# State-space stage: both power factors doubled on VectorE, low columns made once, rows read back per chunk

## The diff under test

- GpSimd has no work in this stage. VectorE makes the last three doublings (m = 8, 16, 32) of both `q` and `v`, in one sequence of 24 instructions a chunk: four multiplications, then four sums.
- The first 8 columns of `v` (powers 0 to 7) and of `q` are made once for all 128 channels, in `v0` and `q0`, ahead of the chunks.
- ScalarE copies a chunk's low columns from there into `vb` and `qb` (`copy_low`), for chunks 0 and 1 when the tables are there, for chunk ch + 2 after the copy of chunk ch's product.
- SP reads rows back chunk by chunk (`load_rows`): after the store of chunk ch it issues 16 DMAs for chunk ch - 1, each of 16 partitions (the chunk's channels) by 512 values; the last two chunks' 32 DMAs follow the last store. The stage ends when all 128 have landed, and attention neither loads nor waits for tiles.
- VectorE's first instruction waits for the three parameter loads alone; `ssm_c` is waited for ahead of `q0`.
- All loops over chunks are written out.

```diff
+    LOW = 8
+        v0 = sb("ssm_v_low", [128, 2, NI, LOW])
+        q0 = sb("ssm_q_low", [128, 2, NI, NCH])
+        tl = sb("ssm_t_low", [128, 2, 2, NI, NCH])
...
-            sp.dma_start(cri[:], T["c_ri"]).then_inc(in_ready, 16)
+            sp.dma_start(cri[:], T["c_ri"]).then_inc(c_ready, 16)
...
+            hs = T["hs"].rearrange("(p a c) i b -> p c i a b", p=2, c=NCH)
+            def load_rows(ch):
+                sp.wait_ge(k_stored[ch % 2], 16 * (ch // 2 + 1))
+                i0 = ch * IC
+                for p in range(2):
+                    for c in range(NCH):
+                        dst = H[i0:i0 + IC, 2 * c + p, :].rearrange("i (a b) -> i a b", b=LB)
+                        sp.dma_start(dst, hs[p, c, i0:i0 + IC]).then_inc(h_loaded, 16)
+            for ch in range(CHUNKS):
+                sp.wait_ge(prod_taken, ch + 1)
+                sp.dma_start(T["hs"][:, ch * IC:(ch + 1) * IC, :], kb[ch % 2][:]).then_inc(k_stored[ch % 2], 16)
+                if ch >= 1:
+                    load_rows(ch - 1)
+            load_rows(CHUNKS - 1)
+            sp.wait_ge(h_loaded, 16 * 2 * NCH * CHUNKS)
...
+            def copy_low(ch):
+                n, i0 = ch % 2, ch * IC
+                if ch >= 2:
+                    act.wait_ge(prod_ready, ch - 1)
+                nc.scalar.copy(vb[n][:, :, :, 0:LOW], v0[:, :, i0:i0 + IC, :]).then_inc(low_copied, 1)
+                nc.scalar.copy(qb[n][:, :, :, 0:NCH], q0[:, :, i0:i0 + IC, :]).then_inc(low_copied, 1)
+            act.wait_ge(low_ready, 2)
+            copy_low(0)
+            copy_low(1)
+            for ch in range(CHUNKS):
+                n = ch % 2
+                act.wait_ge(prod_ready, ch + 1)
+                if ch >= 2:
+                    act.wait_ge(k_stored[n], 16 * (ch // 2))
+                nc.scalar.copy(kb[n][:], ps[n][:]).then_inc(prod_taken, 1)
+                if ch + 2 < CHUNKS:
+                    copy_low(ch + 2)
...
-            dve.wait_ge(in_ready, 64)
+            dve.wait_ge(in_ready, 48)
...
+            dve.wait_ge(c_ready, 16)
+            for r in range(2):
+                gg = ng[:, r, :].unsqueeze(1).unsqueeze(3).to_broadcast([128, 2, NI, NCH])
+                last = V.tensor_tensor(tl[:, r], c, gg, ALU.mult)
+            done(last)
+            V.tensor_tensor(q0[:, 0], tl[:, 1, 1], tl[:, 0, 0], ALU.subtract)
+            done(V.tensor_tensor(q0[:, 1], tl[:, 0, 1], tl[:, 1, 0], ALU.add))
+            V.memset(v0[:, 0, :, 0:1], 1.0)
+            V.memset(v0[:, 1, :, 0:1], 0.0)
+            for k in range(3):
+                last = V.tensor_copy(v0[:, :, :, 1 << k:(1 << k) + 1], z[:, k].unsqueeze(3))
+            done(last)
+            for k in range(1, 3):
+                m = 1 << k
+                old = v0[:, :, :, 1:m]
...
+            dve.sem_inc(low_ready, 2)
+            for ch in range(CHUNKS):
+                n, i0 = ch % 2, ch * IC
+                v, q = vb[n], qb[n]
+                dve.wait_ge(low_copied, 2 * ch + 2)
+                for k in range(3):
+                    m = LOW << k
                     for r in range(2):
+                        zz = z[:, 6 + k, r, i0:i0 + IC].unsqueeze(1).unsqueeze(3).to_broadcast([128, 2, IC, m])
+                        V.tensor_tensor(tq[:, r, :, :, 0:m], q[:, :, :, 0:m], zz, ALU.mult)
+                    for r in range(2):
+                        zz = z[:, 3 + k, r, i0:i0 + IC].unsqueeze(1).unsqueeze(3).to_broadcast([128, 2, IC, m])
+                        last = V.tensor_tensor(tv[:, r, :, :, 0:m], v[:, :, :, 0:m], zz, ALU.mult)
+                    done(last)
+                    V.tensor_tensor(q[:, 0, :, m:2 * m], tq[:, 0, 0, :, 0:m], tq[:, 1, 1, :, 0:m], ALU.add)
+                    V.tensor_tensor(q[:, 1, :, m:2 * m], tq[:, 0, 1, :, 0:m], tq[:, 1, 0, :, 0:m], ALU.subtract)
+                    V.tensor_tensor(v[:, 0, :, m:2 * m], tv[:, 0, 0, :, 0:m], tv[:, 1, 1, :, 0:m], ALU.subtract)
+                    done(V.tensor_tensor(v[:, 1, :, m:2 * m], tv[:, 0, 1, :, 0:m], tv[:, 1, 0, :, 0:m], ALU.add))
+                dve.sem_inc(powers_ready, 1)
...
-        @block.gpsimd
-        def _(pool):
...
-            @block.sync
-            def _(sp):
-                for t in range(2 * NCH):
...
-                        dve.wait_ge(tile_ready, k + 2)
```

More of the change, by code:

```diff
@@ L50, in exponential, with ssm_stage @@
     done(V.scalar_tensor_tensor(out=out, in0=k, scalar=1.0, in1=scale.bitcast(mybir.dt.float32), op0=ALU.add, op1=ALU.mult))
-def ssm_stage(nc, T, preload):
+def ssm_stage(nc, T, H, preload):
     f32 = mybir.dt.float32
     ALU = mybir.AluOpType
-    ACT = mybir.ActivationFunctionType
     NI = 128
@@ L81, in ssm_stage @@
         tq = sb("ssm_tq", [128, 2, 2, IC, AC // 2])
-        tc = sb("ssm_tc", [128, 2, 2, IC, NCH])
         kb = [sb(f"ssm_k{n}", [128, IC, LB]) for n in range(2)]
@@ L85, in ssm_stage @@
         in_ready = sem("ssm_in_ready")
+        c_ready = sem("ssm_c_ready")
         preloaded = sem("ssm_preloaded")
         dve_step = sem("ssm_dve_step")
[L88 to L95, removed]
+        low_ready, low_copied = sem("ssm_low_ready"), sem("ssm_low_copied")
+        powers_ready, prod_ready, prod_taken = sem("ssm_powers_ready"), sem("ssm_prod_ready"), sem("ssm_prod_taken")
         k_stored = [sem(f"ssm_k_stored{n}") for n in range(2)]
-        z_steps = []
+        h_loaded = sem("ssm_h_loaded")
         block = ctx.enter_context(nc.Block())
@@ L175, in _ @@
                 done(V.tensor_tensor(z[:, k + 1, 0, :], w(0), w(1), ALU.subtract))
[L176 to L185, removed]
-                    for r in range(2):
[L187 to L212, removed]
@@ new lines, in _ @@
+            c = cri[:].rearrange("p r (i c) -> p r i c", c=NCH)
+            dve.wait_ge(c_ready, 16)
[6 more added lines that the diff above has]
+            V.memset(v0[:, 0, :, 0:1], 1.0)
@@ new lines, in _ @@
+            V.memset(v0[:, 1, :, 0:1], 0.0)
[6 more added lines that the diff above has]
+                for r in range(2):
+                    zz = z[:, k, r, :].unsqueeze(1).unsqueeze(3).to_broadcast([128, 2, NI, m - 1])
+                    last = V.tensor_tensor(tl[:, r, :, :, 0:m - 1], old, zz, ALU.mult)
+                done(last)
+                V.tensor_tensor(v0[:, 0, :, m + 1:2 * m], tl[:, 0, 0, :, 0:m - 1], tl[:, 1, 1, :, 0:m - 1], ALU.subtract)
+                done(V.tensor_tensor(v0[:, 1, :, m + 1:2 * m], tl[:, 0, 1, :, 0:m - 1], tl[:, 1, 0, :, 0:m - 1], ALU.add))
@@ L241, in _ @@
         @block.tensor
         def _(pe):
[L243 to L262, removed]
+            for ch in range(CHUNKS):
+                n = ch % 2
+                pe.wait_ge(powers_ready, ch + 1)
+                if ch >= 2:
+                    pe.wait_ge(prod_taken, ch - 1)
+                for i in range(IC):
+                    for p in range(2):
+                        h = slice(64 * p, 64 * p + 64)
+                        for r in range(2):
+                            last = nc.tensor.matmul(ps[n][h, i, :], qb[n][h, r, i, :], vb[n][h, r, i, :],
+                                                    start=(r == 0), stop=(r == 1))
+                last.then_inc(prod_ready, 1)
@@ L380, in attention_stage @@
         stats, aggr = sem("stats"), sem("aggr")
-        load = [sem(f"load{k}") for k in range(4)]
-        tile_ready = sem("tile_ready")
         cls_step = sem("cls_step")
@@ L392, in attention_stage @@
         with nc.Block() as block:
-            @block.sync
-            def _(sp):
-                for t in range(2 * NCH):
-                    c, p = t // 2, t % 2
-                    src = T["hs"].rearrange("(p a c) i b -> p c i a b", p=2, c=NCH)[p, c]
-                    dst = H[:, t, :].rearrange("i (a b) -> i a b", b=src.shape[2])
-                    if t >= 4:
-                        sp.wait_ge(load[t % 4], 16 * (t // 4))
-                        sp.sem_inc(tile_ready, 1)
-                    sp.dma_start(dst, src).then_inc(load[t % 4], 16)
-                for n in range(4):
-                    sp.wait_ge(load[n], 16 * NCH // 2)
-                    sp.sem_inc(tile_ready, 1)
             @block.tensor
@@ L1607, in build @@
                 inputs, loads = attention_inputs(nc, inputs_ctx, T, H)
-                ssm_stage(nc, T, loads)
+                ssm_stage(nc, T, H, loads)
                 attention_stage(nc, T, H, inputs)
```

## The computation

```
dt  = exp(log_dt)                                   # 256 channels h
dtA = (-exp(inv_A_real) + 1j * A_imag) * dt[:, None]          # [h, n], n = 64 states
Ct  = B[None] * C / (1 - dtA / 2) * dt[:, None]               # [c, h, n], c = 8 sequences
dA  = (1 + dtA / 2) / (1 - dtA / 2)
V   = exp(log(dA)[:, :, None] * arange(512))                  # dA to the powers 0..511
K   = 2 * einsum('chn,hnl->chl', Ct, V).real                  # [8, 256, 512]: the tokens
h   = concat([cls_tok, K], axis=1)                  # 8 sequences of 257 rows of 512
h   = h + attention(layernorm(h))
h   = h + experts(layernorm(h))
```

## Where the time went without the edit

| | us |
|---|---|
| median of 3 executions | 1471.15 (1470.2 to 1471.45) |
| span of the profiled execution | 1469.6 |
| state-space stage, until attention's first instruction | 207.9 |
| preparation of attention, until the first tile's statistics | 207.9 to 229.1 |

### Profiler output for the unedited kernel

One profiled execution on the slowest core, in us unless ns is written; L12 is line 12 of the kernel. 1 busy time (PEld: TensorE's weight loads), 2 busy tenths in 40 slices (PEclk: granted clock), 3 DMA queues, 4 the chain that ended last, 5 costly groups with the idle time before them and its releaser, 6 DMA issues. The chain is left out here.

```text
span 1469.6 us, 23445 instructions
## 1 busy us (share of the span) xinstructions
PE 1083.5 (74%) x5648; PEld 667.0 (45%) x5649; DVE 663.3 (45%) x1489; ACT 356.2 (24%) x1015; POOL 505.5 (34%) x680
## 2 busy tenths in 40 slices
PE   0222337888877888858898498988988888999880
PEld 0222325767756776744344244434444444444430
DVE  7999953554444456444986432222222222222220
ACT  0000023544534455423100021212111212122210
POOL 1566542212202202100008534445344444444431
PEclk9766557999998999988999699999999999999986
DMA  3000042000000000010041247656675776556755
GB/s 141 15 29 29 14 97 47 2 1 1 1 3 2 1 1 2 2 37 30 0 180 43 97 103 204 138 151 153 166 187 134 210 206 159 152 124 136 198 152 150
DMA packets 50356, 128.48 MB, mean 87 GB/s; under 512 B 21784, under 2 KB 22808, under 8 KB 45424
## 3 DMA queue, kind: packets, MB, share of 16 engines
q0 software_dynamic: 19216, 46.82, 16.2%
q1 hardware_dynamic: 31072, 80.84, 16.0%
HBM read 173.99 MB, written 39.65 MB: 145 GB/s over the span
## 5 line engine op out<-in xcount | busy, mean ns | idle before, releaser
L1444 PE MATMUL ex_gu<-ex_wt,ex_xT 128*128 x680 | 348.5, 638 | 20.1 <-issue 19.8
L1564 POOL DMA_INDIRECT acc_rows<-ex_ys,ex_sidx x84 | 134.9, 1606 | 270.0 <-DMA acc_rows<-ex_ys,ex_sidx 103.6
L1444 PEld LDWEIGHTS ex_gu<-ex_wt,ex_xT 128*128 128x128 f32 x680 | 124.0, 203 | 122.5 <-issue 122.2
L257 PE MATMUL ssm_ps<-ssm_v,ssm_q 64*64 64x64 f32 x1024 | 48.5, 281 | 154.5 <-DVE ssm_v L210 154.5
L1481 PE MATMUL ex_y<-ex_wt,ex_actT 128*128 x336 | 157.9, 592 | 0.0
L1522 DVE TENSOR_SCALAR ex_gc<-ex_gu 128x256 f32<-128x256 f32 x84 | 35.7, 425 | 218.2 <-PE ex_gu L1444 217.6
L611 ACT ACTIVATE at_pg<-at_S,at_nmax 128x129 f32<-128x129 f32 (+1 forms) x256 | 104.8, 423 | 71.8 <-DVE at_nmax L743 65.2
L1503 ACT ACTIVATE ex_ys<-ex_y,ex_share 128x512 f32<-128x512 f32 x84 | 57.7, 687 | 262.1 <-PE ex_y L1481 240.5
L1526 DVE TENSOR_TENSOR ex_act<-ex_sil,ex_uc 128x256 f32<-128x256 f32 x84 | 36.1, 429 | 184.1 <-ACT ex_sil L1497 184.1
L257 PEld LDWEIGHTS ssm_ps<-ssm_v,ssm_q 64*64 64x64 f32 x1024 | 47.6, 190 | 154.9 <-issue 154.9
L743 DVE TENSOR_REDUCE at_nmax<-at_S 128x1 f32<-128x129 f32 (+1 forms) x256 | 81.9, 354 | 78.2 <-PE at_S L475 73.0
(11 more groups left out here) (293 smaller groups left out, 1997.2 us busy)
## 6 DMA issues: line engine op xcount, KB each, us to landing
ex_wt<-in_wexp_dram SPq DMA_DIRECT2D x85, 1536.0 KB
x_rows<-rt_xa SPq DMA_DIRECT2D x16, 272.0 KB
ssm_rows<-ssm_k SPq DMA_DIRECT2D x8, 512.0 KB, 2.6
H<-ssm_rows SPq DMA_DIRECT2D x16, 256.0 KB, 4.7
acc_rows<-H SPq DMA_DIRECT2D x16, 256.0 KB
out_dram<-acc_rows SPq DMA_DIRECT2D x8, 512.0 KB
at_watt<-in_watt_dram SPq DMA_DIRECT2D x1, 1536.0 KB, 8.6
ex_xg<-x_rows,ex_gidx POOLq DMA_INDIRECT x89, 3.7
```

The lines of the kernel that those rows point to most:

```text
L257: last = nc.tensor.matmul(ps[n][h, i, :], qb[n][h, r, i, :], vb[n][h, r, i, :], start=(r == 0), stop=(r == 1))
L1444: last = M(gu[n % 2][:], xT[n % 2][:, kc, :], wt[:, bass.ds(base + kc * 2 * FF, 2 * FF)], start=(kc == 0), stop=(kc == KC - 1))
L1564: P.indirect_dma_start(T["acc"], bass.IndirectOffsetOnAxis(ap=sidx[n % 2][:], axis=0), ys[n % 2][:], None, compute_op=ALU.add).then_inc(sc ...
```

## Forecast, written ahead of the run

VectorE, slowed by GpSimd working beside it, was taken to set the pace. Terms of -56.0 + 12.8 + 0.9 - 3.4 - 0.4 + 15.9 - 0.7 gave -30.9 us, so 1440 us, range 1434 to 1454.

## Measured

The edit saved 2.5% of the run time.

The changed kernel takes 1434.43 us (four executions, 1430.97 to 1439.16) against 1471.3 before: ratio 0.9747, 95% interval 0.972 to 0.9774. A second round of four gave 1434.27, ratio 0.9741 (0.9711 to 0.9771). The forecast was 1440 with a range of 1434 to 1454: the measured time lies at its fast edge.

A forecast was written before the change was run, and what follows sets the result against it.

The forecast's parts named there:

- attention's wait: At attention's first statistics: VectorE's 0.72 us wait for the first tile goes, 0.7 us less.
- SP's queue: At the stage's end: 31 reads at 0.50 us issue behind the last copy, attention starts 19.7 behind it, 15.9 us more.
- A chunk on VectorE: Chunk loop: without GpSimd's hindrance 14.0 us a chunk, 112 for eight in place of 168, 56.0 less.
- Low tables and ScalarE's hop: Ahead of the chunks: making the tables once costs 12.8 us more, chunk 0's wait for ScalarE's copies 0.9 more.
- First wait: Stage start: VectorE no longer waits for ssm_c and starts at 4.4 in place of 7.80, 3.4 us less.
- Product and last copy: After VectorE's last chunk: both stay as before, the copy ending 7.47 us later, at 158.0.
- Slower reads: Rival, SP's row reads: slower than 0.55 us but hidden in the loop up to 0.85, kernel up to 1451; chance 0.24.
- the quarter of 220: First rival's rate for reads into 16 partitions: 0.60 us for 32 KB, kernel 1443 us; the rival's chance 0.24.
- an eighth: Rival, SP's reads: at an eighth of 220 GB/s, 1.2 us each, their queue becomes the bound, kernel 1495; chance 0.09.
- the shapes and not GpSimd: Rival, VectorE's chunks: slow multiplications belong to the 8-column doubling, 20.9 us a chunk, kernel 1495; chance 0.03.

The follow-up runs named there:

- wait_for_c: The changed kernel with VectorE's first instruction waiting for ssm_c again, as before: 1434.30 us.
- late_reads: The changed kernel with the last two chunks' 32 reads moved into attention's block, beside its preparation: 1417.26 us.
- reads_merged: The changed kernel with both halves p of a sequence in one read, 64 reads of 64 KB in place of 128: 1428.14 us.
- pool_busy: The changed kernel with 96 GpSimd instructions added, the old doublings of q on private tiles that nobody reads: 1506.59 us.

## Review

### Why the prediction was right

The mechanism was right in each step but attention's wait, and the gain came out larger than the 30.9 forecast: 35.0 up to the first statistics, 4.1 more, and 36.9 in the median. VectorE's chunks and SP's queue are the terms that were mis-sized.

- **A chunk on VectorE.** 13.70 in place of 14.0, eight of them 109.5 (39.04 to 148.52): 2.5 us more gained. Most of it is the wait behind the sums: 0.14 was taken from a loop, and 0.04 (41.40 to 41.44) is measured behind the first doubling, 0.03 behind the second; behind the third, at the chunk's end, 0.15 stays. Whether the old loop's `ISA` instructions made the difference was not tried.
- **Low tables and ScalarE's hop** 13.80 together (25.24 to 39.04), forecast 13.7; the hop is 0.83 of it, forecast 0.9. **First wait** 2.96 less, forecast 3.4: VectorE started at 4.84, not 4.4, as the load landed later. `wait_for_c` shows this term by itself.
- **Product and last copy** 7.21 behind VectorE (148.52 to 155.73), 7.47 taken over from before.
- **SP's queue.** 17.92 behind the copy, 19.7 forecast, so 14.1 more in place of 15.9. An issue took 0.485 (0.50 forecast), but a landing 2.0, where the 2.6 of a 512 KB store was taken (loads of the same 32 KB had 2.5); the first read followed the copy after 0.40, not 0.55; and from the last landing to the next stage some 0.5 is left of the 17.92, not 1.0. That issuing sets the pace was right, by the 70 GB/s at a share of 0.31. `late_reads` shows the term itself: taken from the path, attention starts 14.8 us sooner behind the copy.
- **Attention's wait** was the step that failed, and that the size nearly came out was luck: the preparation takes 20.39 in place of 21.22, 0.83 less where 0.7 was forecast, but not because a wait went. A wait of 0.64 stands there still, on VectorE's own last sum. A third profile of the unchanged kernel before, `before_third`, puts its 0.72 down to that sum, too, not to SP:

```profile
228.06 1.29 DVE L659 BATCH_NORM_STATS2 at_st<-H 128x6 f32 x2 [0.72 <-DVE H L683]
```

  So the old 0.72 was not for the reads either. And in `before_third` the preparation takes 20.49 us without the change. What got shorter is TensorE's part, with a higher granted clock in that execution (rows of the last section).
- **Rivals.** Slower reads did not come: transfers into 16 partitions reach 87 GB/s in `reads_merged`, 0.38 us for 32 KB, so the rate fell neither to the quarter of 220 nor to an eighth, and the issue, 0.485, stays well under the 0.85 a read up to which reads are hidden in the loop. The Trainium skill ("SBUF — State Buffer", "Door 1: The DMA port swizzle") gives 104 GB/s for 1 MiB into partitions 0 to 15. The 87 here, with pieces of 256 bytes and into other 16 neighbours, lies under that. That the shapes and not GpSimd cost the time is excluded by `pool_busy`.
- **Beyond the stage** the gain shrinks from 35.0 at the first statistics to 32.2 at the experts' first load (825.94 to 793.79), and the medians differ by 36.9. The later stages are not in the forecast, and they vary by themselves: from the first statistics to the experts' first load the four profiles of before take 596.9 to 599.9 us, the changed kernel 599.8 and 599.0. The interval of the medians' difference, 33 to 41 us, holds the 35.0 and reaches almost down to the 32.2.

### What to carry to other kernels

Price an instruction from rows in which the other engine is idle and from rows in which it works: here the factor between them was over five (4.19 and 0.76), and taking the neighbour's work over was cheaper than sharing with it. Before moving transfers from under other work to the end of a block, count their issues behind the last producer: 32 of 0.485 us cost 14 us here, and leaving just those under the next stage's preparation started that stage 14.6 us sooner and its first statistics 13.5. When a wait is put down to a queue that is removed, look whether something else ends at the same moment, and profile the unchanged kernel more than once before a fraction of a microsecond is read as a term.

### What the runs showed of the hardware

- VectorE and GpSimd hold each other up when both work: beside `pool_busy`'s GpSimd instructions VectorE's chunk takes 30.98 us in place of 13.7, that is 17.3 more. The 23 GpSimd instructions in that stretch are worth some 23.6 us, an estimate from the 12.33 that twelve took in the kernel before, themselves beside VectorE. So VectorE lost less than GpSimd's own time, which fits turns for most of that time and not for all of it.
- The preparation of attention runs at a granted clock that differs from one execution to the next, of the same kernel, too, and its length goes with it. Its stretch in the kernel before, in `before_third`, in the changed kernel and in `late_reads`, in this order, columns as in the earlier trace rows:

```profile
207.86:229.08 21.22, 11.07 (x29) 6.69 (x29) 8.39 (x14) 7.83 (x14) 8.23 (x3) 0.58 1.15 198
207.57:228.06 20.49, 10.37 (x29) 6.30 (x29) 8.39 (x15) 7.83 (x14) 8.24 (x3) 0.67 1.16 204
173.65:194.00 20.35, 10.36 (x29) 6.30 (x29) 8.39 (x14) 7.83 (x14) 8.21 (x3) 0.66 0.00 0
159.05:180.50 21.45, 11.42 (x29) 6.79 (x29) 8.38 (x14) 7.83 (x14) 8.21 (x3) 0.57 0.22 49
```

The reads beside the preparation do not decide it: their shares are 1.15, 1.16, 0.00 and 0.22 in the same order. What makes the clock rise sooner in one execution was not tried.
